# A small bias matrix spread over the partitions by DMA instead of by TensorE, and two row additions of GpSimd moved to other stages

### What is the reference?

```python
# part 2 (h is the output of part 1), then part 3
h = h + attention(_layernorm(h))
x = _layernorm(h)                                              # "m" in the kernel
gh = relu(einsum('bsd,hd->bsh', x, gfc1_w) + gfc1_b)
g = (einsum('bsh,eh->bse', gh, gfc2_w) + gfc2_b).mean(axis=1)  # 16 x 8
W1m = W1 + einsum('be,efd->bfd', g, tv_W1)
b1m = b1 + g @ tv_b1
W2m = W2 + einsum('be,edf->bdf', g, tv_W2)
b2m = b2 + g @ tv_b2                                           # the second bias, 16 x 128
lng = ln_g + LN_MERGE * (tv_ln_g - ln_g).sum(axis=0)
lnb = ln_b + LN_MERGE * (tv_ln_b - ln_b).sum(axis=0)           # the last bias row
r = relu(einsum('bsd,bfd->bsf', x, W1m) + b1m[:, None, :])
res = x + einsum('bsf,bdf->bsd', r, W2m) + b2m[:, None, :]
return h + (res - mean(res)) * rsqrt(var(res) + 1e-5) * lng + lnb
```

### What does the change do?

The copy of the gates and the sixteen spread products are gone. TensorE forms the second biases of all sequences as one product of 16 rows, right behind the gates and the first merge block; VectorE adds `fb2` to these 16 rows, one DMA writes them to a buffer in DRAM, and a second DMA reads them back to all 128 partitions. GpSimd adds the last bias row to `res2` one sequence at a time inside the second attention (lag 9), does six of the eight splits of the W2 task vectors in the tail of that pipeline, ten of the second biases ahead of the last stage, and the other six in its turns 1 to 6. TensorE's first two `hidden` wait for the merge blocks bank by bank, and VectorE's first residuals for their own sequence's additions only. Two more places differ: the square root of the first normalization is ahead of the second split there, and the shift of the second attention's first normalization is two instructions of one column each instead of one of two columns.

```diff
...
         b2m = z_all[:, 0:NB * D].rearrange("p (b d) -> p b d", b=NB)
-        gbc = z_all[0:E, NB * D:2 * NB * D].rearrange("p (b d) -> p b d", b=NB)
+        b2_dram = nc.dram_tensor("b2_rows", [NB, D], F32, kind="Internal").ap()
         hid2 = z_all[:, NB * D:2 * NB * D].rearrange("p (u f t) -> p u f t", u=2, f=4)
 
...
         o_s = prob[:, :, 0, :]
+        b2row = prob[0:NB, 0, 1, 0:D]
         nmax = sb("nmax", [P, 2, 2])
         rmax = sb("rmax", [P, 2, 2])
...
         stored = [sem("stored_even"), sem("stored_odd")]
+        b2_written, b2_spread = sem("b2_written"), sem("b2_spread")
 
         pe_code, peT, ident, avg, diag, merge_c = (
...
 
-        BEFORE_BIASES = 4
+        BEFORE_BIASES = 1
 
         def merge_bank(c):
...
                              o_s[:, par, :].rearrange("p (k d) -> p k d", k=2)).then_inc(stored[par], 16)
+
+            sp.wait_ge(biases_ready, 2)
+            sp.dma_start(b2_dram, b2row).then_inc(b2_written, 16)
+            sp.wait_ge(b2_written, 16)
+            rows = b2_dram.rearrange("b d -> (b d)").rearrange("(o d) -> o d", o=1)
+            sp.dma_start(z_all[:, 0:NB * D], rows.broadcast_to([P, NB * D])).then_inc(b2_spread, 16)
 
             with sp.Fori(0, NB // 2) as pair:
...
                 merge_w1(c)
-            pe.wait_ge(gates_ready, 7)
             for c in range(FCH):
-                mm = pe.matmul(bank[6][:, c * NB:(c + 1) * NB], tvb1[:, c * P:(c + 1) * P], gT[:],
+                pe.matmul(bank[6][:, c * NB:(c + 1) * NB], tvb1[:, c * P:(c + 1) * P], gT[:],
                                start=True, stop=True)
-            mm.then_inc(biases_pe, 1)
-            for q in range(4):
-                after(pe, biases_ready, q)
-                for b in range(4):
-                    mm = pe.matmul(bank[4 + q % 2][:, b * P:(b + 1) * P], gbc[:, 4 * q + b, :], tvb2,
-                                   start=True, stop=True)
-                mm.then_inc(biases_pe, 1)
+            pe.matmul(bank[6][0:NB, FCH * NB:FCH * NB + D], gT[:], tvb2, start=True, stop=True)\
+                .then_inc(biases_pe, 1)
             for c in range(8 + BEFORE_BIASES, 16):
                 merge_w1(c)
...
             h_b, o_b = bank[0:4], bank[6:8]
-            pe.wait_ge(merged_dve, 32)
-            pe.wait_ge(biases_ready, 5)
+            pe.wait_ge(biases_ready, 2)
 
             def hidden(b, u):
...
                 for f in range(FCH):
+                    if b < 2:
+                        pe.wait_ge(merged_dve, 29 + 2 * b + f // 2)
                     after(pe, relu2_act, 4 * (b - 1) - (2 if f < 2 else 0))
                     dst = h_b[2 * u + f // 2][:, (f % 2) * T:(f % 2 + 1) * T]
...
             def project_out(b, u):
+                if b == 0:
+                    pe.wait_ge(merged_dve, 32)
                 after(pe, res_ready, b - 1)
                 for k in range(2):
...
                 after(dve, n_ready, b - 1)
-                dve.scalar_tensor_tensor(nm1[:, u, :], mv1[:, u, :, 0], -1.0, rs1[:, u, :],
-                                         mult, mult).then_inc(shift1_ready, 1)
+                for k in range(2):
+                    ins = dve.tensor_scalar(nm1[:, u, k:k + 1], mv1[:, u, k, 0:1], rs1[:, u, k:k + 1], -1.0,
+                                            mult, mult)
+                ins.then_inc(shift1_ready, 1)
 
             def add_hn(b, u):
...
             gates_dve(1, bank[5])
-            dve.tensor_copy(gbc, gT[:].unsqueeze(2).to_broadcast([E, NB, P])).then_inc(gates_ready, 1)
             for c in range(8, 8 + BEFORE_BIASES):
                 merged(c)
...
                               fb1.unsqueeze(2).to_broadcast([P, FCH, NB]), add).then_inc(biases_ready, 1)
-            for q in range(4):
-                dve.wait_ge(biases_pe, 2 + q)
-                dve.tensor_tensor(b2m[:, 4 * q:4 * q + 4, :], bank[4 + q % 2][:].rearrange("p (b d) -> p b d", b=4),
-                                  fb2.unsqueeze(1).to_broadcast([P, 4, D]), add).then_inc(biases_ready, 1)
+            dve.tensor_tensor(b2row, bank[6][0:NB, FCH * NB:FCH * NB + D], fb2[0:NB, :], add)\
+                .then_inc(biases_ready, 1)
             dve.wait_ge(gates_ready, 6)
             dve.tensor_copy(gdiag_hi, gdiag[:].rearrange("p b x -> p (b x)")).then_inc(gdiag_split, 1)
...
             def residual_d(b, u):
-                if isinstance(b, int) and b == 0:
-                    dve.wait_ge(mb_ready, NB)
-                    dve.wait_ge(hlb_ready, NB)
+                dve.wait_ge(mb_ready, b + 1)
+                dve.wait_ge(hlb_ready, b + 1)
                 after(dve, out_ready, b + 1)
                 dve.tensor_tensor(r_s[:, u, :], bank[6 + u][:, 0:T], x13[:, b, :], add).then_inc(res_ready, 1)
...
             split_x(0, 0)
+            root(0)
             split_x(1, 1)
-            root(0)
             pipeline(pool, [(split_hidden, 2), (skip(2, split_x), 0)], NCH)
             def split_tv2(k):
...
             split_tv2(1)
+            pool.wait_ge(bparts_dve, 2)
             root(1)
-            split_tv2(2)
-            split_tv2(3)
-
-            def split_more(b, u):
-                if isinstance(b, int) and b in (1, 3, 5, 7):
-                    split_tv2(4 + b // 2)
+
+            def split_more(i):
+                if NB <= i < NB + 6:
+                    split_tv2(2 + i - NB)
 
             def rstd_h(b, u):
...
 
+            twice = lambda t: t.rearrange("p (k d) -> p k d", k=2)
+
+            def add_bias_row(b, u):
+                after(pool, m_ready, b + 1)
+                pool.tensor_tensor(twice(res2[:, b, :]), twice(res2[:, b, :]),
+                                   lng[:, 1, :].unsqueeze(1).to_broadcast([P, 2, D]), ALU.add).then_inc(hlb_ready, 1)
+
             def keep_m(b, u):
                 after(pool, m_ready, b + 1)
...
 
-            pipeline(pool, [(rstd_h2, 7), (keep_m, 8), (rstd_h, 0), (split_more, 0)], NB)
-
-
-            pool.wait_ge(bparts_dve, 2)
-            pool.wait_ge(h2_ready, NB)
-            pool.wait_ge(m_ready, NB)
-            twice = lambda t: t.rearrange("p (k d) -> p k d", k=2)
-            with pool.Fori(0, NB) as b:
-                pool.tensor_tensor(twice(res2[:, b, :]), twice(res2[:, b, :]),
-                                   lng[:, 1, :].unsqueeze(1).to_broadcast([P, 2, D]), ALU.add).then_inc(hlb_ready, 1)
+            pipeline(pool, [(rstd_h2, 7), (keep_m, 8), (rstd_h, 0), (add_bias_row, 9)], NB, in_tail=split_more)
+
+
             pool.wait_ge(m_kept, NB)
-            pool.wait_ge(biases_ready, 5)
-            with pool.Fori(0, NB) as b:
+            pool.wait_ge(b2_spread, 16)
+
+            def add_second_bias(b):
                 pool.tensor_tensor(twice(x13[:, b, :]), twice(x13[:, b, :]),
                                    b2m[:, b, :].unsqueeze(1).to_broadcast([P, 2, D]), ALU.add).then_inc(mb_ready, 1)
+
+            for b in range(10):
+                add_second_bias(b)
 
 
...
 
-            pipeline(pool, [(split_d, 0), (rstd_d, 3)], NB, unroll=4)
+            def second_bias_later(b, u):
+                if 10 + b < NB:
+                    add_second_bias(10 + b)
+
+            pipeline(pool, [(split_d, 0), (rstd_d, 3), (second_bias_later, 1)], NB)
 
 
```

### What did one profiled run look like?

One profiled execution on the slowest core, in us unless ns is written; L12 is line 12 of the kernel. 1 busy time (PEld: TensorE's weight loads), 2 busy tenths in 40 slices (PEclk: granted clock), 3 DMA queues, 4 the chain that ended last, 5 costly groups with the idle time before them and its releaser, 6 DMA issues. The chain is left out here.

```text
span 299.2 us, 6138 instructions
## 1 busy us (share of the span) xinstructions
PE 268.3 (90%) x1814; PEld 242.2 (81%) x1814; DVE 237.8 (79%) x723; ACT 162.5 (54%) x451; POOL 167.1 (56%) x240
## 2 busy tenths in 40 slices
PE   5999999978999996178889999989899899999991
PEld 4899999966777774057779998979899899999990
DVE  1898888966668867457899999877769729999985
ACT  2165555662646537347789998544000287777640
POOL 1532236113766746564455554236969676888762
PEclk9999999997999999659999999999979999999997
DMA  7994000000000000000000000000000001111111
GB/s 214 375 432 181 2 1 2 1 0 2 0 0 1 2 2 0 0 0 2 1 2 1 1 3 1 3 1 0 2 2 0 0 2 35 38 36 37 37 55 53
DMA packets 6559, 11.44 MB, mean 38 GB/s; under 512 B 504, under 2 KB 5240, under 8 KB 6144
## 3 DMA queue, kind: packets, MB, share of 16 engines
q1 hardware_dynamic: 6528, 11.06, 10.4%
HBM read 8.96 MB, written 2.10 MB: 37 GB/s over the span
## 5 line engine op out<-in xcount | busy, mean ns | idle before, releaser
L848 ACT ACTIVATE z_all<-bank,b1m 128x256 f32<-128x256 f32 x64 | 25.1, 476 | 18.4 <-PE bank L707 18.4
L1192 POOL TENSOR_SCALAR onehot<-z_all,res 128x256 fp32r<-128x256 int32 x16 | 14.8, 928 | 32.7 <-PE bank L465 26.6
L717 PE MATMUL bank<-w2m,z_all 128*128 128x128 f32 x256 | 31.0, 275 | 0.0
L1231 POOL TENSOR_TENSOR hid_lo<-hid_act,hid_hi 128x512 fp32r<-128x512 f32 x16 | 20.7, 1299 | 17.5 <-ACT hid_hi L772 16.5
L717 PEld LDWEIGHTS bank<-w2m,z_all 128*128 128x128 f32 x256 | 29.9, 192 | 0.0
L1176 DVE SCALAR_TENSOR_TENSOR prob<-qk_s,rs,res 128x128 f32<-128x128 f32 x32 | 25.4, 833 | 1.2 <-DVE qk_s L1167 0.7
L1293 POOL TENSOR_TENSOR x_lo<-w1m,x_hi 128x512 fp32r<-128x512 f32 x16 | 21.0, 1312 | 0.0
L705 PE MATMUL bank<-w_hi,x_hi 128*128 128x256 f32 x64 | 19.6, 306 | 0.9 <-DVE w2m L1119 0.8
L984 DVE TENSOR_SCALAR hid_hi<-bank,nbvec 128x512 fp32r<-128x512 f32 x16 | 12.0, 747 | 10.3 <-PE bank L545 9.4
L746 ACT ACTIVATE probT<-bank 128x512 f32<-128x512 f32 x16 | 9.6, 597 | 19.4 <-PE bank L483 19.4
L841 ACT ACTIVATE w_hi<-mT 128x256 fp32r<-128x256 f32 x16 | 6.9, 431 | 23.5 <-DVE w2m L1119 21.7
(11 more groups left out here) (228 smaller groups left out, 933.4 us busy)
## 6 DMA issues: line engine op xcount, KB each, us to landing
tv<-in_tv_W SPq DMA_DIRECT2D x2, 2048.0 KB, 16.5
out<-prob SPq DMA_DIRECT2D x16, 128.0 KB, 1.8
z_all<-in_x SPq DMA_DIRECT2D x1, 1024.0 KB, 8.2
later_in<-in_later SPq DMA_DIRECT2D x1, 647.0 KB
z_all<-in_x SPq DMA_DIRECT2D x2, 256.0 KB, 4.8
z_all<-in_x SPq DMA_DIRECT2D x1, 512.0 KB, 6.2
res<-in_ffn SPq DMA_DIRECT2D x1, 512.0 KB, 9.0
res<-in_tables SPq DMA_DIRECT2D x1, 261.5 KB, 2.8
```

The costliest lines, as they stand in the source:

```text
L717: mm = pe.matmul(o_b[u][:, k * P:(k + 1) * P], hid2[:, u, f, k * P:(k + 1) * P], w2m[:, b, f, :], start=(f == 0), stop=(f == FCH - 1))
L848: act.activation(hid2[:, u, f, :], bank[2 * u + f // 2][:, f % 2 * T:(f % 2 + 1) * T], ACT.Relu, bias=b1m[:, f, b:b + 1]).then_inc(relu2_a ...
L1231: pool.tensor_tensor(hid_lo[:, f, :], hid_act[:, k, :], hid_hi[:, f, :].bitcast(F32), ALU.subtract).then_inc(lo_pool, 1)
```

### How long did it take before?

| | |
|---|---|
| time, median of 3 runs | 302.64 us (301.32 to 303.06) |
| the profiled execution | 300.99 us, span 299.2 us |
| mean granted TensorE clock | 0.959 of full speed |
| TensorE (PE) busy | 268.3 us, 90% of the span |
| VectorE (DVE) busy | 237.8 us, 79% |
| GpSimd (POOL) busy | 167.1 us, 56% |
| ScalarE (ACT) busy | 162.5 us, 54% |
| DMA load of 1024 KB, token ids spread over 128 partitions | 8.2 us from issue to landing |

### What did the forecast say?

TensorE was taken to set the time between attention two and the last stage, VectorE and GpSimd following. Savings of 6.0 us less losses of 1 and 0.7 us: net 4.3 us off 302.6 us; predicted 298.2 us, range 294.5 to 301.5.

### Faster or slower?

The edit saved 0.72% of the run time.

| | before | changed |
|---|---|---|
| time, median of 20 runs each | 302.35 us | 299.69 us (297.75 to 301.54) |
| ratio to before, 95% interval | | 0.9928 (0.9904 to 0.9952) |
| profiled execution | 300.99 us, span 299.2 us | 298.99 us, span 297.2 us |

A forecast was written before the change was run, and what follows sets the result against it.

The forecast's parts named there:

- The products: Between attention two and the last stage: sixteen second-bias products, 3.96 us on TensorE, become one of 0.25 us, saving 3.7 us.
- a fall of the granted clock behind them: Merge blocks right behind the products: clock of 0.68 (four blocks 5.4 instead of 3.84 us) expected to go, saving 1.5 us.
- the wait for the last block: Ahead of the last stage: TensorE's 0.78 us wait for the last merged block, saved by waiting bank by bank, 0.8 us.
- The step that failed: In attention two: GpSimd has 1.38 us free per turn, so an add of 0.70 us fits; no loss counted.
- its way to the other side: GpSimd's adds slow VectorE 0.3 us in sixteen attention turns, clock dip stays, late adds count fully: 305 us; slower 0.11.
- The wait for the spread: Ahead of the last stage: ten adds follow an 8 us spread plus 2 us write, first split at 233: 1 us lost.
- The late additions: In the last stage: six GpSimd adds of 0.70 us overrun 0.47 us idle per turn, 1.4 us in all; 0.7 us lost.
- VectorE's backlog: In the last stage: VectorE, busy 35.99 of 36.40 us, trails enough to hide half of the 1.4 us overrun.

### Why was the prediction right on the cause and missed the loss in attention two?

**The main cause.** The kernel got faster because TensorE no longer forms the second biases spread over the partitions: the stretch from the last gates to the first W2 block fell from 14.84 to 9.72 us. With the sixteen products put back into the changed kernel the time rose from 299.69 to 306.17 us; some 1.6 us of that is a fall of the granted clock that was deeper there than before the change. By the trace, waiting bank by bank for the merged blocks gave another 1.05 us; no run took these waits out alone. About two thirds of these 6.2 us were given back, and the time fell from 302.35 to 299.69 us (ratio 0.9928, 0.9904 to 0.9952); 298.2 us was forecast (298.3 us by its own sum).

**What was to be saved: 6.0 us forecast, 6.2 us measured, in part by luck.** The products were put at 3.7 us, a fall of the granted clock behind them at 1.5 us, the wait for the last block at 0.8 us. In the profiled execution the sixteen products of 3.96 us became one of 0.39 us, the granted clock was 1.00 where it had been 0.68, and TensorE entered the last stage without a wait. The reason given for the clock, the sixteen products, was too simple. Of six traces with the one product the clock held in four, where the seven W1 blocks took 6.52 us. It fell in the two whose only common edit puts GpSimd's row additions back behind the attention: to 0.81 (7.94 us) and to 0.69 (9.23 us), so the slower of the two levels, 1.2 and 2.4 GHz, was granted for part of that stretch. In these two, as before the change, VectorE's last step of the gates ran beside the row additions and took 0.41 to 0.44 us instead of 0.29 us, and TensorE stood idle ahead of the blocks for 1.20 to 1.23 us instead of 1.08 us. With the sixteen products back and the wait of 1.08 us the clock fell too (0.55 behind them). So the products are not what the fall needs, and moving the row additions away may have kept the clock as much as dropping the products did. No run separates the two, and what decides the fall stays open.

**The step that failed: attention two was said to cost nothing, because GpSimd had 1.38 us free per turn (1.19 to 1.38 us over the full turns) and an add takes 0.70 us.** It does fit: GpSimd was still idle for 1.08 us per turn. But the attention grew by 2.78 us, since VectorE, not GpSimd, lost the time. In the tail of the attention (its last turns, in which no new sequence starts) a pair of VectorE's value scaling took 1.97 us instead of 0.48 us; it began while GpSimd's row add ran and ended when the split behind that ended, at about 184.6 us. The tail grew from 22.06 to 25.88 us, full turns from 3.92 to 4.13 us (1.2 us over six of them). The turns ahead of these became 2.15 us shorter (31.68 us). Some 1.2 us of that is the splits' absence, as two runs with the new shift and no row addition in the turns show, one with the splits there (33.18 us) and one without (31.98 us); part of the rest is scatter, as the same code took 32.35 to 32.51 us in three other traces. The splits' move into the tail was not priced at all. Nor is 2.78 us the whole price in every execution: TensorE waits 1.63 us for the fifth pair of the tail, and in two other traces with the same attention code its granted clock fell behind that wait (0.54 and 0.51 in 3 us), which made the tail 27.18 and 27.05 us and the attention 91.4 us.

Three runs hold this up. With GpSimd's work in attention two put back as it was before the change, the attention took 86.40 us instead of 89.39 us, and the time was 297.31 us. With one wait more, which starts each split only after that turn's value scaling, the pair fell to 0.94 us, the tail to 23.73 us and the time to 297.28 us, though GpSimd did the same work. With the row additions alone put back behind the attention the tail was 24.00 us. The prediction had this case, GpSimd slowing VectorE in each turn by 0.3 us, as its way to the other side. It was real: 0.2 us in a full turn, the shift's part included, and some 0.6 us in each of the six turns of the tail.

The Trainium skill's page "SBUF — State Buffer", section "Who interferes with whom", says that VectorE and GpSimd share one pair of SBUF ports, that a VectorE instruction in a two-port mode, which `tensor_scalar` between SBUF operands can enter, contends for them with GpSimd, and that whoever issues first holds them for the whole instruction while the other stands. It also says that a VectorE instruction with two SBUF inputs contends with a GpSimd instruction that reads SBUF. The trace agrees with both: the `tensor_scalar` pair of 1.97 us (no view shows its mode), and before the change the shift, with two SBUF inputs, at 1.21 us instead of 0.16 us beside a split.

**The shift in two instructions was not priced.** It takes 0.32 us instead of 0.15 us. Where VectorE paces the turns this counts: as one instruction again the full turns took 4.01 us instead of 4.13 us, and the time was 298.0 us (ratio 0.9888, 0.9831 to 0.9944, which overlaps with that of the changed kernel). With the GpSimd work of before and the two instructions a full turn took 3.99 us. So either relief alone brings most of the full turns back. Four of the five long pairs of the tail stayed long with the one instruction (1.94, 1.50, 1.01 and 1.71 us), so the shift does not explain the tail.

**The wait for the spread was put at 1 us; there was none.** It was sized at 10 us from the row to the landing. From the end of the row's addition (217.49 us) to GpSimd's first second bias (223.78 us) it was 6.3 us: the write took 1.4 us and the spread of 1 MB 4.7 us, where a load of that size at the kernel's start, among others, took 8.2 us. GpSimd's first split ended at 232.77 us, and TensorE came at 234.73 us.

**The late additions were put at 0.7 us and cost 1.0 us.** The last stage took 53.69 us instead of 52.67 us. With the six additions left out it took 52.83 us, and TensorE's waits for GpSimd's split operands, 1.4 us in all, shrank to 0.2 us. VectorE's backlog, which was to hide half of an overrun of 1.4 us, hid less.

### What carries over to other kernels?

Idle time of an engine shows that an operation fits into its queue, not that it is free: look which instructions of the neighbour will run at the same moment, and whether they lengthen. In a trace a pair that ends exactly when another engine's operation ends, at three or four times its usual length, is the sign; moving the guest operation behind that pair, by one wait, can bring as much as moving it to another stage (297.28 and 297.31 us here, though the profiled execution of the second also lost 1.4 us to the clock behind the gates). A value that is the same on all partitions can be left as rows and spread by DMA, if there are some 6 us of other work to hide that.

### What did the runs show of the hardware?

- A GpSimd operation of 1.27 us lengthens a VectorE `tensor_scalar` pair of 0.48 us between SBUF tiles to 1.49 us alone, and to 1.97 us together with an addition of 0.72 us ahead of it; another such pair (`x_s`) went from 0.60 to 0.75 us in full turns beside the additions. In each case the pair lost 0.2 to 0.4 us less than was left of GpSimd's work when it began (1.01 of 1.22, 1.49 of 1.89, 0.15 of 0.41 us).
- A spread of 8 KB from DRAM to 128 partitions, 1 MB written, landed in 4.7 us on an otherwise quiet DMA (4.3 to 4.7 us over six traces), against 8.2 us for a load of 1 MB among others at the start of the kernel before.
- The granted clock behind the gates, with the one product, held at 1.00 in the four traces in which TensorE had stood idle for 1.08 us ahead of the blocks, and fell to 0.81 and 0.69 in the two with 1.20 and 1.22 us. Behind a wait of 1.63 us in the tail it held in one trace and fell in three (0.51 to 0.55 in 3 us), so the length of the wait alone does not tell.
